# One layer on eight cores: down products moved into the fourth group's scan, and a gate transfer moved behind K's write

## The chip, the cores and the metric

The kernel runs on the 8 cores of one Trainium2 chip. Each core has TensorE (PE, the matrix engine), VectorE (DVE), ScalarE (ACT), GpSimdE (POOL), a queue engine SyncE (SP) and 16 DMA engines. The cores don't talk to each other; the metric is the device time in microseconds of the slowest core. Before the change it was 207.28 us (median of three runs, 207.03 to 207.59).

## The reference

The input x has 32 sequences, 128 channels and 2048 positions. First a long convolution along the positions (a state-space kernel K made of 64 complex modes for each channel, plus D times the input), masked behind each sequence's length; then a gated feed-forward layer whose products are of whole numbers from -127 to 127; then x is added:

```python
K = 2.0 * einsum('hn,hnl->hl', Ct, exp(P)).real     # P = dtA * position
y = irfft(rfft(x, n=2L) * rfft(K, n=2L))[..., :L] + x * D
y = y * (position < length)
x_flat = y.reshape(-1, 2048).astype(bfloat16)
qg, sg = dynamic_quant(x_flat, inv_gate)            # scale = max|row * inv| / 127, then round
qu, su = dynamic_quant(x_flat, inv_up)
gate = (qg @ w_gate.T) * sg * s_wgate               # w_gate, w_up: 1024 x 2048
up = (qu @ w_up.T) * su * s_wup
inter = clip(silu(gate) * up, -10, 10).astype(bfloat16)
qi, si = dynamic_quant(inter, inv_inter)
out = x + (qi @ w_down.T) * si * s_wdown            # w_down: 2048 x 1024
```

So the 2048 positions of one sequence and channel are one row of the feed-forward layer; the layer has 4096 rows and the three weights of 2 million numbers each are read by every core.

## The kernel before

Each core takes 16 channels, that is 512 rows, in four groups of 4 channels (`GROUPS`, `CPG`); one group is 128 rows, the height of a tile. The program of every engine is an order written out by hand, one list for each engine, and semaphores tie them together: an engine that waits holds up whatever stands behind it in its list.

For one group g the work is as follows.

- **Tables.** K is built once from the modes (line 455 writes it to device memory, "K's write"; its landing is `k_out`). `load_t(g)` (line 408) reads it back shifted, as a table of 512 KB. `make_d(g)` on POOL (600) or DVE builds the modes' powers, `high_c`/`low_c` cut them into a 16-bit value and its rest (`tab_c`), `turn_b(g)` (1476) transposes that on TensorE into `tab_b`, cut by `high_b` on ACT (724) and `low_b` on DVE (1141).
- **Input.** `load_x(g, c)` (398) brings 256 KB of x for channel c into a slot; `high_part` on ACT (703) and `low_part` on POOL or DVE (536, 1181) cut it into two 16-bit tiles. A slot is free again when the low part is done (`u_lo`).
- **Scan.** `states(g)` (1507) makes the inputs of seven blocks' states; six steps `double(g, n)` (1534) carry the state from block to block. Between two steps ACT writes `high_states` (728), then DVE `low_states` (1133).
- **Outputs of the convolution.** `within(g, c)` and `from_states(g, c)` (1546, 1569) write y, `y_rows` on ACT copies it out, `turn_y(g)` (1585) transposes it.
- **Rows.** `scaled`, `largest`, `scale` on DVE (1252 to 1274) find the scale of each row, ACT rounds the gate's half and POOL the up's half, `turn_q` transposes them and ACT's `turned_q` copies them to `qT`.
- **Feed-forward.** `gate_up(g, n)` (1616) makes 16 products of 128x512 for each of four halves (n = 0, 1 gate; 2, 3 up; `up_both` both up halves at once for group 0). DVE's `gate` and `up`, ACT's `silu` and POOL's `weighted` join them, `inner`, `largest_inner`, `scale_inner` on DVE and `rounded_inner` on ACT make the whole numbers, `turn_inner` transposes them, and `down(m, n)` (1674) makes 8 products for each of four pieces. DVE's `result(m, n)` (1328) scales a piece and adds the residual that `residual(m, n)` (414) has loaded; `store` sends it out.

The groups overlap: while the feed-forward part of one group runs, the scan of the next runs between its products. A scan step can stand inside a loop of products (`steps`, line 1640).

Weights come by POOL's DMA queue (q0 in the profile), which reads 32-bit numbers and writes bf16: `w_gate` in five transfers (two of four blocks, then two blocks; behind K's write two and four), `w_up` in four, `w_down` in five of which the last waits for rooms of tiles of group 1. Everything else comes by SP's queue (q1). `down(0, 0)` waits for all of `w_down`:

```python
            def down(m, n):
                if n == 0:
                    if m == 0:
                        pe.wait_ge(wd_in, 16 * 5)
```

Several tiles share a room. The transposed whole numbers `qiT_of` lie in `tab_t`, so in the kernel before the fourth group's table, read into `tab_t` too, waits for `dn_done` 4, the four down pieces of group 0. The PSUM banks (`s_ps`, `mm_ps`, `y_ps`, `tp_ps`) are shared in the same way: `dn_ps[0]` is `s_ps` and `mm_ps`, and `states(3)` writes `s_ps`.

Of the kernel before, what the change touches and what calls it, by code (L numbers as in the profile page):

```python
# [23 lines left out]
CPG = P // B  # L24
GROUPS = H // CPG
# [32 lines left out]
def program(nc, x_tok, x_conv, lens, params, d_row, w_gate, s_gate, w_up, s_up, w_down, s_down, inv_gate, inv_up,  # L58
            inv_inter, out):
    ctx = ExitStack()  # L60
    with ctx:
# [110 lines left out]
        SLOT = (0, 1, 2, 3, 4, 5, 6, 7, 0, 1, 8, 0, 1, 0, 1, 0)  # L172
# [10 lines left out]
        tab_t_of = [(tab_t1 if g == 1 else tab_t[:, :, :, :]).rearrange("p a b c -> p a (b c)").rearrange(  # L183
# [100 lines left out]
        dn_ps = [SS + MM] + [MM + YY] * (TAIL - 1) + [SS + MM, YY + SS + MM]  # L284
# [57 lines left out]
        x_in = [sem(f"x_in{s}") for s in range(2 * CPG + 1)]  # L342
# [54 lines left out]
        def _(sp):  # L397
            def load_x(g, c):

                n = CPG * g + c  # L400
                if SLOT[n] == 8:

                    sp.wait_ge(spread_done, ROWS)
                if slot_before(n) >= 0:
                    sp.wait_ge(u_lo, slot_before(n) + 1)
# [8 lines left out]
            def residual(m, n):  # L414
# [3 lines left out]
                elif n == 0:  # L418

                    sp.wait_ge(spread_done, SPREADS)  # L420
                elif n == 2:

                    sp.wait_ge(d_ready, GROUPS - 2)
# [72 lines left out]
        def _(pool):  # L496
# [62 lines left out]
            load_w(0, 8, 2)  # L559
# [91 lines left out]
            load_w(0, 10, 2)  # L651
# [32 lines left out]
            low_part(3, 3)  # L684
            weighted(1, 0)
            weighted(1, 1)
            rotation(3)
# [14 lines left out]
        def _(act):  # L702
# [161 lines left out]
            high_states(0, 4)  # L864
            high_c_half(1, 0, d1_ready, c1_hi)
            high_states(0, 5)
            high_states(0, 6)
            spread(1)
# [59 lines left out]
            high_b(3, 0)  # L928
            high_b(3, 1)
            rounded_gate(2)  # L930
            for n in range(4):
                high_states(3, n)
            turned_q(2, 0)
            for n in range(4, STATES):
                high_states(3, n)
# [20 lines left out]
        def _(dve):  # L956
# [442 lines left out]
            scaled(2, 0)  # L1399
            dve.wait_ge(qT_done, 8)  # L1400
# [3 lines left out]
            result(0, 0)  # L1404
            result(0, 1)
            low_b(3, 0)
            low_b(3, 1)
            largest(2, 0)
            scale(2, 0)
            largest(2, 1)  # L1410
            scale(2, 1)
            low_states(3, 0)
            result(0, 2)
            low_states(3, 1)
            result(0, 3)
            low_states(3, 2)
# [452 lines left out]
```

## Time and profile before

| | us |
|---|---|
| median of three runs | 207.28 |
| profiled execution | 208.5 |
| span of its slowest core (core 3) | 206.7 |
| spans of all cores | 196.8 to 206.7 |
| PE busy, share of the span | 180.2, 87% |
| DVE | 140.5, 68% |
| ACT | 91.7, 44% |
| POOL | 83.7, 40% |
| q0 (weights), share of 16 DMA engines | 40.4% |
| q1 (all else) | 32.5% |

The span is the time from a core's first to its last instruction; the profiled execution is longer by what lies around the span. TensorE is busy for most of it, but its matmuls are pipelined and a busy TensorE is not one at its peak. In the chain of waits (the chain that ended last) TensorE has 47% and DMA 26%; its largest single line is the landing of `w_down`, 17%. Of the time in 40 slices, the DMA engines are full in nearly all of the first 22 (up to 113 us), the granted clock of TensorE falls in slices 23 and 24, and in the last. "Idle before" in a row of a timeline is the time in which the engine stood still just before it, and what ended that.

### The profile page before, as it was taken

Reading aid. Unit: us, or ns where it says so; the run is one execution under the profiler, and the core shown is the slowest. Engines: PE = TensorE matmul, PEld = TensorE weight load, DVE = VectorE, ACT = ScalarE, POOL = GpSimd, SP = SyncE. Lnnn points to the kernel's source line nnn. Section 1 sums busy time; section 2 is a strip of 40 time slices with the busy share of each in tenths; the row PEclk is TensorE's granted clock in tenths of the full one; section 3 lists DMA queues with packets and bytes.
Section 4 is the critical chain, followed back from the end, with each engine's and each line's share of the span. In section 5 each row is a group of like instructions: output and inputs, shape, how many; then the busy total and the mean of one; then the engine's idle time right before and its main releaser. Section 6 shows DMA issues by size and latency. Waiting matters only on the chain.

```text
span 206.7 us, 3591 instructions; the slowest of 8 cores (196.8 to 206.7 us)
## 1 busy us (share of the span) xinstructions
PE 180.2 (87%) x1368; PEld 102.8 (50%) x1368; DVE 140.5 (68%) x295; ACT 91.7 (44%) x169; POOL 83.7 (40%) x106
## 2 busy tenths in 40 slices
PE   1999697969969999898896599998999999999980
PEld 0333184447545498355662256466744545544440
DVE  6999996965994322969939059955299956258550
ACT  2499963545676383246572313355601254310200
POOL 7649405203965935940562560300000070040970
PEclk9999999999999999999999669999999999999997
DMA  2999994999999999999999211886004795000565
GB/s 67 188 158 236 187 191 86 163 178 209 153 215 189 171 205 154 173 152 155 174 189 211 98 51 55 148 163 92 6 0 101 121 210 179 0 2 3 120 182 104
DMA packets 14711, 28.11 MB, mean 136 GB/s; under 512 B 1740, under 2 KB 4060, under 8 KB 14438
## 3 DMA queue, kind: packets, MB, share of 16 engines
q0 software_dynamic: 5344, 12.58, 40.4%
q1 hardware_dynamic: 9350, 15.29, 32.5%
q8 instruction: 11, 0.18, 0.3%
q14 instruction: 6, 0.05, 0.1%
HBM read 36.24 MB, written 4.22 MB: 196 GB/s over the span
## 4 chain that ended last, share of the span: by engine, by line
PE 47%; DMA 26%; DVE 10%; SPq 6%; ACT 4%; issue 4%; POOL 0%; POOLq 0%
DMA wd<-w_down 17%; PE y_ps L1635 10%; DMA inv_gu<-x_conv 9%; PE mm_ps L1635 7%; PE s_ps L1695 6%; PE y_ps L1695 3%; PE mm_ps L1695 3%; DVE amax L1265 3%; PE y_ps L1576 3%; PE y_ps L1563 3%; SPq L448 2%; PE tp_ps L1612 2%; PE s_ps L1635 2%; PE s_ps L1540 2%; SPq L406 2%
## 5 line engine op out<-in xcount | busy, mean ns | idle before, releaser
L648 POOL TENSOR_SCALAR xs<-xs,rs 128x2048 f32<-128x2048 f32 x4 | 7.9, 1970 | 50.6 <-DVE rs L1274 50.6
L1258 DVE TENSOR_TENSOR xs<-tp_ps,inv_gu 128x1024 f32<-128x1024 bf16 x16 | 18.6, 1218 | 9.3 <-PE tp_ps L1593 9.3
L1635 PE MATMUL y_ps<-wu,qT 128*128 128x512 bf16 x96 | 22.0, 379 | 0.0
L1635 PE MATMUL mm_ps<-wg,qT 128*128 128x512 bf16 x96 | 21.4, 379 | 0.0
L1265 DVE TENSOR_REDUCE amax<-xs 128x1 f32<-128x2048 f32 x8 | 18.2, 2276 | 0.0
L1695 PE MATMUL s_ps<-wd,tab_t 128*128 128x512 bf16 (+1 forms) x48 | 13.0, 435 | 4.4 <-DMA wd<-w_down 4.4
L770 ACT ACTIVATE qT<-tp_ps 128x1024 bf16<-128x1024 int16 x14 | 13.7, 1020 | 6.3 <-PE tp_ps L1612 6.1
L736 ACT ACTIVATE xst<-s_ps,sign 128x128 f16<-128x128 f32 x21 | 7.7, 365 | 18.2 <-PE s_ps L1540 16.5
L1136 DVE SCALAR_TENSOR_TENSOR xst<-s_ps,sign,xst 128x128 f16<-128x128 f32 x21 | 7.3, 347 | 11.8 <-ACT xst L736 11.8
L643 POOL TENSOR_TENSOR q_gate<-q_gate,sw_u 128x512 f32<-128x512 f32 x8 | 10.0, 1272 | 11.9 <-ACT q_gate L777 11.9
L1635 PEld LDWEIGHTS mm_ps<-wg,qT 128*128 128x128 bf16 x96 | 9.3, 98 | 10.6
L1635 PEld LDWEIGHTS y_ps<-wu,qT 128*128 128x128 bf16 x96 | 8.9, 97 | 9.5
L747 ACT ACTIVATE y<-y_ps 128x512 bf16<-128x512 f32 x16 | 9.3, 599 | 8.4 <-PE y_ps L1576 8.4
L753 ACT ACTIVATE xs<-xs,rs 128x2048 f32<-128x2048 f32 x3 | 6.0, 2002 | 14.8 <-DVE rs L1274 14.8
L1540 PEld LDWEIGHTS s_ps<-xst,lam 128*128 128x128 f16 x216 | 7.0, 96 | 10.3 <-issue 9.8
L1695 PE MATMUL mm_ps<-wd,tab_t 128*128 128x512 bf16 (+1 forms) x56 | 12.0, 364 | 0.0
L1540 PE MATMUL s_ps<-xst,lam 128*128 128x32 f16 x216 | 8.1, 176 | 3.8 <-DVE xst L1136 3.6
L1695 PEld LDWEIGHTS s_ps<-wd,tab_t 128*128 128x128 bf16 x48 | 5.4, 114 | 11.9 <-DMA wd<-w_down 4.9
L1713 PE MATMUL tp_ps<-wd,pick 10*128 10x512 f32 x8 | 7.4, 1072 | 4.3 <-DMA wd<-s_down 4.3
L1563 PE MATMUL y_ps<-u,tab_t 128*128 128x512 f16 x36 | 9.7, 378 | 0.9 <-ACT y L747 0.9
L1576 PE MATMUL y_ps<-xst,tab_c 128*128 128x224 f16 x72 | 8.6, 259 | 1.9 <-issue 1.9
L708 ACT ACTIVATE u<-x_stage 128x512 f16<-128x512 f32 x9 | 5.4, 624 | 10.4 <-DMA x_stage<-x_conv 10.4
(245 smaller groups left out, 399.2 us busy)
## 6 DMA issues: line engine op xcount, KB each, us to landing
wu<-w_up POOLq DMA_DIRECT2D x4, 1024.0 KB, 42.0
wg<-w_gate POOLq DMA_DIRECT2D x3, 1024.0 KB, 18.4
wd<-w_down POOLq DMA_DIRECT2D x3, 1024.0 KB, 26.1
x_stage<-x_conv SPq DMA_DIRECT2D x9, 256.0 KB, 9.7
inv_gu<-x_tok SPq DMA_DIRECT2D x2, 1024.0 KB, 10.5
out<-inv_gu SPq DMA_DIRECT2D x7, 256.0 KB, 4.1
tab_t<-kpad SPq DMA_DIRECT2D x3, 512.0 KB, 6.3
qT<-x_conv SPq DMA_DIRECT2D x4, 256.0 KB, 9.7
```

Of the source, the lines that this page charges most:

```text
L643: pool.tensor_tensor(out=gate, in0=gate, in1=sw_u[:, part], op=ALU.mult).then_inc(weighed, 1)
L648: pool.tensor_scalar(xs[:, 1, :], xs[:, 1, :], rs[:, 1:2], ROUND, ALU.mult, ALU.add).then_inc(t_ready[1], 1)
L736: act.activation(xst_of[g][:, 0, :, B * a:B * b], s_of[g][:, :, B * a:B * b], ACT.Copy, scale=sign[:, 0:1]).then_inc(x_hi[g % 2], 1)
L747: act.activation(y[:, :, c, :], y_ps[:, c % 2, :].rearrange("p (i b) -> p i b", b=B), ACT.Copy, scale=1.0 / KSCALE).then_inc(y_ready, 1)
L770: act.activation(qT[:, n // 2, 8 * (n % 2):8 * (n % 2) + 8, :].rearrange("p k t -> p (k t)"), qT_ps[i][n].bitcast(I16), ACT.Copy).then_inc ...
L1258: last = dve.tensor_tensor(out=xs[:, g, part], in0=tp_ps[:, half, :], in1=inv_gu[:, g, part], op=ALU.mult)
L1265: dve.tensor_reduce(amax[:, g:g + 1], xs[:, g, :], axis=AX.X, op=ALU.max, apply_absolute_value=True).then_inc(amax_ready, 1)
L1540: last = pe.matmul(s_of[g][:, c, B * n + B:B * n + 2 * B], lam_of[g][:, w, c, :, :].rearrange("p f n -> p (f n)"), xst_of[g][:, v, c, B * ...
L1563: pe.matmul(y_ps[:, s, :], tab_t_g[:, c, 0:P, w], u[:, c, v, :], start=(w == 0 and v == 0), stop=False, skip_group_check=True)
L1576: last = pe.matmul(blocks(y_ps[:, s, :], 2 + odd, STATES), tab_c[:, c, w, P * odd:P * odd + P], xst[:, v, c, :].rearrange("p (k b) -> p k ...
L1635: last = pe.matmul(gu_ps[m][n], qT[:, g, k, :], w[:, k, 512 * half:512 * half + 512], start=(k == 0), stop=(k == NB - 1))
L1695: last = pe.matmul(dn_ps[m][n][:, 0:width], qiT_of[m % 2][:, k, :], wd[:, k, first:first + width], start=(k == 0), stop=(k == KIN - 1))
```

## The change

Seven edits belong together.

1. On TensorE, `down(0, 0)` and `down(0, 1)` move from behind `gate_up(1, 1)` to behind `gate_up(1, 2)`, with two scan steps inside them; `down(0, 2)` and `down(0, 3)` move behind `turn_q(2, 1)`. `turn_b(3)` and `states(3)` move ahead, and the sixth step moves into `gate_up(1, 3)`. `dn_ps[0]` becomes `mm_ps` for all four pieces, so `s_ps` is free for `states(3)`, which now waits for the copies of the transposed whole numbers (`qiT_sb`) and not for results.
2. The table of group 3 is read into `d_last`, as that of group 1 is, and so no longer waits for the down products but for `make_d(3)`.
3. The last two inputs of group 3 get slots of their own, in `xo` (the room of residual pieces 0 and 1), and all four inputs of that group are issued when `states(2)` is done.
4. The residual pieces of group 0 are issued behind that table; pieces 0 and 1 wait until POOL's two last low parts have read the slots.
5. On DVE, `low_b(3)` moves ahead of `scaled(2, 1)` and the gates, the two reductions of group 2 and the first two results stand between scan steps, and results 2 and 3 behind `scale_inner(1)`. On ACT, `high_c(3)`, the last high parts and `high_b(3)` move ahead. On POOL, `rotation(3)` moves ahead of `weighted(1)`.
6. The third gate transfer (blocks 8 to 11), before in two halves on either side of K's write, is one transfer behind it.
7. In the first group's scan the spread of constant row 12 moves one step ahead, on TensorE and ACT.

No product is added or left out. The core of the diff, the lists of ACT and DVE cut:

```diff
-        SLOT = (0, 1, 2, 3, 4, 5, 6, 7, 0, 1, 8, 0, 1, 0, 1, 0)
+        x_slots += [xo[:, n, :] for n in range(2)]
+        SLOT = (0, 1, 2, 3, 4, 5, 6, 7, 0, 1, 8, 0, 1, 0, 9, 10)
...
-        tab_t_of = [(tab_t1 if g == 1 else tab_t[:, :, :, :]).rearrange("p a b c -> p a (b c)").rearrange(
+        tab_t_of = [(tab_t1 if g % 2 else tab_t[:, :, :, :]).rearrange("p a b c -> p a (b c)").rearrange(
...
-        dn_ps = [SS + MM] + [MM + YY] * (TAIL - 1) + [SS + MM, YY + SS + MM]
+        dn_ps = [MM + MM] + [MM + YY] * (TAIL - 1) + [SS + MM, YY + SS + MM]
...
                 if m > 0:
                     sp.wait_ge(o_out[n], 16 * m)
-                elif n == 0:
-
-                    sp.wait_ge(spread_done, SPREADS)
+                elif n < 2:
+
+                    sp.wait_ge(u_lo, 3 * CPG + 3 + n)
...
             load_x(2, CPG - 1)
-            residual(0, 0)
-            residual(0, 1)
+            sp.wait_ge(s_done, 3 * CPG)
             for c in range(CPG):
                 load_x(3, c)
-            residual(0, 2)
-            residual(0, 3)
+            sp.wait_ge(d_ready, GROUPS - 2)
+            load_t(3)
+            for n in range(4):
+                residual(0, n)
             store(0, 0)
             store(0, 1)
-
-            sp.wait_ge(dn_done, 4)
-            load_t(3)
...
             load_w(0, 4)
-            load_w(0, 8, 2)
...
             pool.wait_ge(k_out, 16)
-            load_w(0, 10, 2)
+            load_w(0, 8)
             load_w(0, 12)
...
             low_part(3, 3)
+            rotation(3)
             weighted(1, 0)
             weighted(1, 1)
-            rotation(3)
...
             y_rows(2, 3)
+            high_c(3)
             turned_q(1, 1)
             rounded_inner(0)
-            high_c(3)
-            turned_inner(0)
             high_part(3, 2)
             high_part(3, 3)
+            turned_inner(0)
+            high_b(3, 0)
+            high_b(3, 1)
             silu(1, 0)
...
             scaled(2, 0)
+            low_b(3, 0)
+            low_b(3, 1)
             dve.wait_ge(qT_done, 8)
             scaled(2, 1)
...
                 if g == 3:
 
-                    pe.wait_ge(o_ready, 2)
+                    pe.wait_ge(qiT_sb, 2)
...
+                if m == 1:
+                    pe.wait_ge(o_ready, 4)
...
-                if m == 0 and n >= 2:
-
-                    pe.wait_ge(g_scaled, n + 1)
+                if m == 0 and n < 2:
+
+                    pe.wait_ge(g_scaled, n + 3)
+                elif m == 0:
+
+                    pe.wait_ge(o_ready, n - 1)
```

In rows the change reads as follows (engine order as built; line, operation, written tile <- read tiles, size, count). TensorE before, from `gate_up(1, 1)` on (L1635 with `wg`), the down products L1695, `turn_b(3)` L1500, `states(3)` L1528, scan steps L1540:

```order
L1635 MATMUL mm_ps<-wg,qT 128x512 x16
L1695 MATMUL s_ps<-wd,tab_t 128x512 x16
L1500 MATMUL y_ps<-xst,tab_c 128x128 x24
L1695 MATMUL mm_ps<-wd,tab_t 128x512 x16
L1528 MATMUL s_ps<-u,tab_b 128x224 x24
L1635 MATMUL y_ps<-wu,qT 128x512 x4
L1540 MATMUL s_ps<-xst,lam 128x32 x12
```

and after the change, from the same place on (`turn_b(3)` now stands just ahead of these rows; the lines of the same functions are 5 to 10 further down):

```order
L1640 MATMUL mm_ps<-wg,qT 128x512 x16
L1533 MATMUL s_ps<-u,tab_b 128x224 x24
L1640 MATMUL y_ps<-wu,qT 128x512 x6
L1545 MATMUL s_ps<-xst,lam 128x32 x12
L1640 MATMUL y_ps<-wu,qT 128x512 x10
L1705 MATMUL mm_ps<-wd,tab_t 128x512
L1545 MATMUL s_ps<-xst,lam 128x32 x12
L1705 MATMUL mm_ps<-wd,tab_t 128x512 x10
L1545 MATMUL s_ps<-xst,lam 128x32 x12
L1705 MATMUL mm_ps<-wd,tab_t 128x512 x5
```

The first product with `wd` moved behind `states(3)`, a whole up half and a scan step. SP's queue before, behind the first two tables (x slots `x_stage`, residual pieces `xo` and `z_room`, table `tab_t`):

```order
L410 DMA tab_t<-kpad 128x4x512
L406 DMA x_stage<-x_conv 128x512
L424 DMA xo<-x_tok 128x512 x2
L406 DMA x_stage<-x_conv 128x512 x4
L424 DMA z_room<-x_tok 128x512 x2
L432 DMA out<-xo 128x512 x2
L410 DMA tab_t<-kpad 128x4x512
```

and now:

```order
L414 DMA tab_t<-kpad 128x4x512
L410 DMA x_stage<-x_conv 128x512 x3
L410 DMA xo<-x_conv 128x512 x2
L414 DMA d_last<-kpad 128x4x512
L428 DMA xo<-x_tok 128x512 x2
L428 DMA z_room<-x_tok 128x512 x2
L436 DMA out<-xo 128x512 x2
```

The inputs of the fourth group and its table moved ahead of the residual pieces and of the first stores.

## Rows read from the trace of the kernel before

**Rows 1.** Cores: span and mean granted TensorE clock
```profile
core 2: 206.5 us, clock 0.990
core 3: 206.7 us, clock 0.977
```

**Rows 2.** Chain of waits, 79 to 131 us: start us, us, what
```profile
81.09 35.04 DMA wd<-w_down
```

**Rows 3.** PE timeline, core 3: start us, us, engine, line, op, count, [idle before <-releaser]
```profile
108.14 3.62 PE L1635 MATMUL mm_ps<-wg,qT 128*128 128x512 bf16 x16
116.17 6.57 PE L1695 MATMUL s_ps<-wd,tab_t 128*128 128x512 bf16 x16 [4.41 <-DMA wd<-w_down]
122.58 1.50 PE L1500 MATMUL y_ps<-xst,tab_c 128*128 128x128 f16 x24
...
127.38 2.46 PE L1528 MATMUL s_ps<-u,tab_b 128*128 128x224 f16 x24
```

**Rows 4.** PE timeline, core 4: its first down products
```profile
112.20 3.63 PE L1695 MATMUL s_ps<-wd,tab_t 128*128 128x512 bf16 x16 [2.81 <-DMA wd<-w_down]
```

**Rows 5.** PE timeline, core 6: its first down products
```profile
113.42 6.51 PE L1695 MATMUL s_ps<-wd,tab_t 128*128 128x512 bf16 x16 [3.25 <-DMA wd<-w_down]
```

**Rows 6.** A stretch of core 3: length, engines' busy us, PEclk, DMA, GB/s
```profile
103.35:148.69 45.34, 39.69 (x331) 23.37 (x329) 26.45 (x41) 19.63 (x30) 12.75 (x10) 0.92 0.57 115
```

**Rows 7.** PE timeline, core 3: first step of the first scan
```profile
34.10 0.45 PE L1540 MATMUL s_ps<-xst,lam 128*128 128x32 f16 x12 [1.07 <-DVE xst L1136]
```

**Rows 8.** POOL timeline, core 3: make_d(3), low_c(3), the last low part
```profile
88.01 2.37 POOL L616 TENSOR_TENSOR tab_b<-tab_b,d_last 128x1024 f32<-128x1024 f32 x1
...
107.10 2.14 POOL L633 TENSOR_TENSOR tab_c<-tab_b,tab_c 128x1024 f16<-128x1024 f32 x1 [1.86 <-ACT tab_c L721]
...
116.67 1.16 POOL L542 TENSOR_TENSOR u<-x_stage,u 128x512 f16<-128x512 f32 x1 [2.58 <-ACT u L708]
```

**Rows 9.** ACT timeline, core 3: two high parts
```profile
32.68 0.63 ACT L708 ACTIVATE wd<-inv_gu 128x512 f16<-128x512 f32 x1 [1.31 <-DMA inv_gu<-x_conv]
...
115.96 0.63 ACT L708 ACTIVATE u<-x_stage 128x512 f16<-128x512 f32 x1 [3.17 <-DMA x_stage<-x_conv]
```

**Rows 10.** DVE timeline, core 3: group 2's multiplications, one of its reductions
```profile
107.52 4.62 DVE L1258 TENSOR_TENSOR xs<-tp_ps,inv_gu 128x1024 f32<-128x1024 bf16 x4 [3.18 <-PE tp_ps L1593]
...
125.38 2.27 DVE L1265 TENSOR_REDUCE amax<-xs 128x1 f32<-128x2048 f32 x1
```

**Rows 11.** PE timeline, core 0: first step of the first scan
```profile
32.83 0.45 PE L1540 MATMUL s_ps<-xst,lam 128*128 128x32 f16 x12 [0.29 <-DVE xst L1136]
```

**Rows 12.** DMA issue of K's write: KB, us from issue to landing
```profile
kpad<-q_gate SPq DMA_DIRECT2D x1, 16.0 KB, 3.6
```

**Rows 13.** DMA queue, 95 to 100 us: packets, MB, share of 16 engines
```profile
q0 software_dynamic: 215, 0.80, 101.3%
```

**Rows 14.** DMA queues, 45 to 50 us
```profile
q0 software_dynamic: 282, 0.57, 77.3%
q1 hardware_dynamic: 280, 0.50, 32.2%
```

**Rows 15.** DMA queues, 65 to 70 us
```profile
q0 software_dynamic: 229, 0.46, 65.9%
q1 hardware_dynamic: 231, 0.41, 40.8%
```

**Rows 16.** DMA queues, 55 to 60 us, a table load among them
```profile
q0 software_dynamic: 317, 0.64, 77.2%
q1 hardware_dynamic: 309, 0.32, 26.8%
```

**Rows 17.** DMA queue, 130 to 132 us: the fourth group's table load alone
```profile
q1 hardware_dynamic: 197, 0.20, 102.6%
```

**Rows 18.** PE timeline, core 2: its first down products
```profile
117.46 5.06 PE L1695 MATMUL s_ps<-wd,tab_t 128*128 128x512 bf16 x16 [4.95 <-DMA wd<-w_down]
```

**Rows 19.** DMA issue of a residual piece, 105.2 to 106 us
```profile
z_room<-x_tok SPq DMA_DIRECT2D x1, 256.0 KB, 12.1
```

More of the change, by code:

```diff
@@ L341, in program @@
         tt_in = [sem(f"tt_in{s}") for s in range(2)]
-        x_in = [sem(f"x_in{s}") for s in range(2 * CPG + 1)]
+        x_in = [sem(f"x_in{s}") for s in range(2 * CPG + 3)]
         d_step = sem("d_step")
@@ L403, in load_x @@
                     sp.wait_ge(spread_done, ROWS)
+                if SLOT[n] > 8:
+                    sp.wait_ge(spread_done, SPREADS)
                 if slot_before(n) >= 0:
@@ L864, in _ @@
             high_states(0, 4)
+            spread(1)
             high_c_half(1, 0, d1_ready, c1_hi)
@@ L867, in _ @@
             high_states(0, 6)
-            spread(1)
             high_c_half(1, 1, d1_ready, c1_hi)
@@ L919, in _ @@
             y_rows(2, 3)
+            high_c(3)
             turned_q(1, 1)
             rounded_inner(0)
-            high_c(3)
-            turned_inner(0)
             high_part(3, 2)
             high_part(3, 3)
+            turned_inner(0)
+            high_b(3, 0)
+            high_b(3, 1)
             silu(1, 0)
             silu(1, 1)
-            high_b(3, 0)
-            high_b(3, 1)
+            high_states(3, 0)
+            high_states(3, 1)
             rounded_gate(2)
[L931 to L935, printed above, removed]
+            high_states(3, 2)
+            high_states(3, 3)
+            turned_q(2, 0, 0, 1)
+            high_states(3, 4)
+            turned_q(2, 0, 1, 2)
+            high_states(3, 5)
+            high_states(3, 6)
             turned_q(2, 1)
@@ L1403, in _ @@
             gate(1, 1)
[L1404 to L1407, printed above, removed]
+            low_states(3, 0)
             largest(2, 0)
             scale(2, 0)
+            low_states(3, 1)
             largest(2, 1)
             scale(2, 1)
[L1412 to L1415, printed above, removed]
             low_states(3, 2)
+            result(0, 0)
             low_states(3, 3)
             up(1, 0)
+            low_states(3, 4)
+            result(0, 1)
             inner(1, 0)
-            low_states(3, 4)
             low_states(3, 5)
@@ L1428, in _ @@
             scale_inner(1)
+            result(0, 2)
+            result(0, 3)
             dve.wait_ge(qiT_done, 4)
@@ L1633, in gate_up @@
                     if m == 0 and n == 0 and k % 4 == 0:
-                        pe.wait_ge(wg_in[k // 4], 32 if k == 8 else 16)
+                        pe.wait_ge(wg_in[k // 4], 16)
                     last = pe.matmul(gu_ps[m][n], qT[:, g, k, :],
@@ L1672, in _, with down @@
             TURN_AT = KIN - 4
-            def down(m, n):
+            def down(m, n, steps={}):
                 if n == 0:
@@ L1696, in down @@
                                      start=(k == 0), stop=(k == KIN - 1))
+                    if k in steps:
+                        double(*steps[k])
                 last.then_inc(dn_done, 1)
@@ L1745, in _ @@
             double(0, 3)
+            spread(12, 13)
+            double(0, 4)
             within(0, 0)
-            double(0, 4)
+            double(0, 5)
             within(0, 1)
-            double(0, 5)
-            spread(12, 13)
             from_states(0, 0)
@@ L1791, in _ @@
             turn_inner(0)
+            turn_b(3)
             gate_up(1, 1)
-            down(0, 0)
-            down(0, 1)
-            turn_b(3)
+            states(3)
+            gate_up(1, 2, {5: (3, 0)})
+            down(0, 0, {0: (3, 1)})
+            down(0, 1, {2: (3, 2)})
+            turn_q(2, 0)
+            gate_up(1, 3, {0: (3, 3), 7: (3, 4), 14: (3, 5)})
+            turn_q(2, 1)
             down(0, 2)
             down(0, 3)
-            states(3)
-            gate_up(1, 2, {3: (3, 0), 9: (3, 1), 15: (3, 2)})
-            turn_q(2, 0)
-            gate_up(1, 3, {2: (3, 3), 10: (3, 4)})
-            turn_q(2, 1)
             within(3, 0)
-            double(3, 5)
             within(3, 1)
```

## The prediction, on record before the changed kernel ran

> **What bounds the kernel now.** I read the spans of the cores first, then the chain of waits, then TensorE's timeline, then the DMA queues. The spans show which core sets the time: core 3 with 206.7 us, core 2 just behind it [rows 1]. The profiled execution took 208.5 us, so 1.8 us lie around the span of its slowest core; the median of the runs shown is 207.28, 1.2 us less. I work in the profile's own microseconds and take the difference off the median. The chain has one piece that is not computing: the last quarter piece of `w_down`, issued at 81.09, lands 35.04 us later [rows 2]. TensorE's timeline shows what that does. `gate_up(1, 1)` ends at 111.76, the first down products wait 4.41 us for the weight, and then their 16 matmuls take 6.57 us, where 16 matmuls of the same shape took 3.62 just before [rows 3]. So the wait costs twice: 4.41 us of idleness and 2.95 us at the lower of the clock's two levels, 7.36 us together.
>
> The other cores tell when the clock falls. On core 4 TensorE idled 2.81 us at this place and the same 16 matmuls took 3.63 us, on core 6 it idled 3.25 us and they took 6.51 [rows 4, 5]. An idle gap of 2.8 us cost only itself here, one of 3.25 us cost some 2.9 us more.
>
> From the start of `gate_up(1, 0)` to the start of `turn_y(3)`, where the order of the change joins the old one again, 45.34 us pass, of which TensorE is busy 39.69 [rows 6]. Without the 4.41 us the idleness left in this stretch is 45.34 - 39.69 - 4.41 = 1.24 us. Behind it the order on all engines is the old one, and TensorE's work is dense, so a gain here reaches the end whole.
>
> **The change part by part.**
>
> *Down products moved.* No matmul is added or removed. `turn_b(3)`, `states(3)`, `gate_up(1, 2)` and the first scan step now stand between `gate_up(1, 1)` and `down(0, 0)`. A row's last 0.16 us lies under the next row, so I count 1.34, 2.30 and 3.46 us from the rows with 1.50, 2.46 and 3.62 [rows 3], and 0.30 for the step (0.45 [rows 7], less the same overlap): 7.4 us. TensorE then asks for `w_down` at 111.6 (111.76 less 0.16) + 7.4 = 119.0 on core 3, if these pieces are ready. They are: `turn_b(3)` needs `low_c(3)`, which ended at 107.10 + 2.14 = 109.24 and now comes nearly 2 us earlier, because ACT's `high_c(3)` moved ahead of the two turned copies that kept POOL waiting 1.86 us [rows 8]. `states(3)` needs the fourth group's low parts; they came last at 116.67 + 1.16 = 117.8, because the last transfer of x kept ACT waiting 3.17 us until 115.96 [rows 8, 9]. With slots of their own these transfers start when `states(2)` is done, before the up products of group 0, and POOL gets to the low parts right behind `low_c(3)`: 107.4 + 2 x 1.16 = 109.7. DVE's `low_b(3)` moved ahead of `scaled(2, 1)` and both gates: `scaled(2, 0)` is the first half of four multiplications that began at 107.52 and took 4.62 us [rows 10], so it ends at 109.83, and `low_b(3)` about a microsecond later, while `gate_up(1, 1)`, behind `turn_b(3)`, runs to 113. So nothing but the weight should hold TensorE here.
>
> *The scan's steps among the products.* Each step waits for ACT and then DVE. DVE now does its two reductions of 2.27 us between steps [rows 10], and ACT its rounding beside them. Between the first and second step TensorE has 11 matmuls (2.4 us at 0.216), which hides the first reduction; between the second and third it has 10 (2.16 us) against a reduction and a low part, which leaves it some 0.5 us short. The bounds are 0 and, if nothing hid the reductions, 2 x 2.27 = 4.5 us. I take 1.24 us for all small waits of the stretch, as before, since these are the same steps with as much TensorE work between them.
>
> *K's write and the gate weights.* Half a third transfer of `w_gate` leaves the time before K's write. What it frees: core 3's ACT waited 1.31 us for the last x of group 1 at 32.68 [rows 9], and the first scan step 1.07 us for DVE; on core 0 the same step waited 0.29 us [rows 7, 11], which is the chain's own latency. The difference, 0.78 us, goes if x lands earlier; bounds 0 (core 2's front was bound otherwise) and 1.3. K's write was issued behind the x transfers and took 3.6 us to land [rows 12]; with them out of the way I take 1.4 us less (0 to 1.6), and all later transfers start that much earlier. The spread of constant row 12, on TensorE now before `double(0, 4)`, I cost at nothing: DVE's part of that step covers it, and uncovered it would be the one matmul's own time.
>
> *When the weight lands.* This term decides. From K's write on the DMA engines are full until the last piece of `w_down`. Alone, the weights' queue moves 0.80 MB in 5 us [rows 13], 0.16 MB per us. Beside x transfers it moves 0.57 MB while 0.50 MB of the others pass, or 0.46 beside 0.41 [rows 14, 15]: the others cost 0.46 to 0.83 MB of weights per MB, 0.64 in the middle. Beside a table load it lost 0.16 MB (1.0 us) while 309 small packets passed [rows 16]; a table of 0.52 MB is 512 of them (197 packets made 0.20 MB [rows 17]), so 1.7 us. Alone such a table needs 5.2 us (0.20 MB in 2 us), the upper bound; 0 the lower. Then: half a gate transfer, 0.52 MB, put behind K's write, +3.3; the fourth group's table, now read as soon as `make_d(3)` ends on POOL at 88.01 + 2.37 = 90.4 [rows 8] and so ahead of the landing, +1.7; the four residual pieces (1.05 MB, 0.68 MB of weights) out from before the landing, -4.2 (3.0 to 5.4); but issued at about 108 to 110, behind the low parts, most of them (0.9 of 1.05 MB) pass before 119 and come back, +3.6; earlier start, -1.4. Sum +3.0 us, so 119.1 on core 3 against an asking time of 119.0 - 0.8 = 118.2: late by 0.9, of which the 0.5 us that the third step waits anyway hides a part; 0.4 us remain. No clock falls at such a gap.
>
> *Core 3:* 206.7 - 7.36 - 0.78 + 0.4 = 199.0. *Core 2:* it idled 4.95 us and its products took 5.06 [rows 18], so it can give 4.95 + 1.43 = 6.38; no gain in front; its weight lands at 120.5, asked for at about 119.75; 206.5 - 6.38 + 0.25 = 200.4. Core 2 is then the slowest, 6.3 us below 206.7. The profiled execution would be 202.2, the median 207.28 - 6.3 = 201.0.
>
> **The rivals.**
>
> *The weight is late and the clock falls again.* The table load takes 5.2 us from the weights instead of 1.7. For it: alone it is slow, 1 KB a packet [rows 17]. Against: beside weights it cost far less [rows 16]. The landing is 122.6 on core 3, the gap 4.4 us: 206.7 - 8.14 + 4.4 - 0.5 + 2.95 = 205.4, so 206.0 for the median.
>
> *The weight is in time on every core, and no core's front is late.* Then core 3's 206.7 - 8.14 = 198.6 is the slowest, 199.2 for the median. For it: core 2's late front is one execution's.
>
> *Slower.* Place: the table load and the x transfers of group 4, now in the queue beside `w_down`, 90 to 116 us. Mechanism: the two queues take turns packet by packet, and if a turn of a 1 KB packet takes as long as one of the weights' large packets (5 us / 215 [rows 13]), 512 turns cost 11.9 us instead of 1.7. The landing is then 129.3, the gap 11.1: 206.7 - 8.14 + 11.1 - 0.5 + 2.95 = 212.1, so 212.7. It becomes slower than before as soon as the weight lands 7.8 us later on core 3 than it did (gap 5.7, where 5.7 - 0.5 + 2.95 eats 8.14). For it: 282 packets of one queue stand beside 280 of the other [rows 14]. The Trainium skill ("DMA: Bandwidth & Descriptors", "Queues, rings and completion order") says that each DMA engine goes round the queues that have work, a packet at a time; the counts agree. Against: the weights lost 20%, not half, beside 309 such packets [rows 16], so a turn of a small packet is short.
>
> *The residual holds DVE.* `result(0, 0)` now stands between scan steps and waits for a residual piece issued only behind `low_part(3, 2)`, at about 108; such a piece took 12.1 us to land at this load [rows 19], 120, and it is wanted at about 122. A landing later than that holds the scan by the same amount; I put this into the late cases.
>
> **How the numbers follow.** Forecast (weight late by at most 2.5 us, 200.0 to 202.5): 0.50. In time everywhere (198.3 to 200.0): 0.20. Late, the clock falls (202.5 to 207): 0.20, of which 0.03 end within 0.3% of before. Slower: 0.10, of which 0.01 within 0.3%. About 0.3% (0.6 us) is what a measurement of this kernel can tell from no change. So faster 0.87, same 0.04, slower 0.09. The range reaches from 198.3 to 205.4 and leaves out the slower case, the late end of the clock's and a little below; the forecast's own range is 200.0 to 202.5.
>
> **What would show it.** Right: in the new profile the first down group follows the scan's first step with a gap under 1.5 us on the slow cores, its 16 matmuls run at 0.216 us each, no slice of TensorE's clock falls behind the first, `states(3)` starts right behind `gate_up(1, 1)`, and the first x wait of ACT at 32 us is gone. Wrong: `w_down` landing after 121 with TensorE waiting over 3 us for it and a slice at the lower clock; `states(3)` or `turn_b(3)` waiting for ACT, DVE or POOL; a residual ending a wait of DVE; or waits of over 1 us between scan steps, which would put the reductions where I counted nothing.

## The result

The changed kernel takes 200.16 us (median of four executions, 199.77 to 201.91), the kernel before 207.44 beside it; the ratio is 0.9668 (95% interval 0.9609 to 0.9727). The prediction was 201.0 us. Executions in which one half of the chip took clearly longer at a lower granted clock, or which took over 1.5% more than the fastest of their kernel, are left out of the ratios; the medians count every execution.

The profiled execution took 200.29 us. The spans of the new slowest core, of the two that [rows 1] show of before, and of the next slowest:

```profile
core 1: 198.7 us, clock 0.989
core 2: 196.7 us, clock 0.995
core 3: 195.2 us, clock 0.996
core 4: 198.4 us, clock 0.998
```

The eight spans lie between 195.2 and 198.7 us, where they lay between 196.8 and 206.7. TensorE is busy for 178.8 us (180.2 before), DVE 140.2, ACT 91.9, POOL 83.0; in the chain that ended last TensorE has 62% (47%) and DMA 1% (26%). The granted clock and the DMA engines in 40 slices of core 1:

```profile
PEclk9999999999996999999999999999999999999999
DMA  2999964999999999999999992113802574000244
```

The low clock of before behind the wait for `w_down` is gone. A single low slice is left, the thirteenth, on this core and at another place; it is taken up below. The prediction had said that no slice would fall behind the first, so this sign of it was missed.

TensorE of core 3 through the changed order (start us, us, line, operation, count, [idle before]), which answers to [rows 3]:

```profile
106.90 3.62 PE L1640 MATMUL mm_ps<-wg,qT 128*128 128x512 bf16 x16
110.35 2.46 PE L1533 MATMUL s_ps<-u,tab_b 128*128 128x224 f16 x24
...
113.94 0.46 PE L1545 MATMUL s_ps<-xst,lam 128*128 128x32 f16 x12
114.25 2.32 PE L1640 MATMUL y_ps<-wu,qT 128*128 128x512 bf16 x10
116.99 0.39 PE L1705 MATMUL mm_ps<-wd,tab_t 128*128 128x512 bf16 x1 [0.43 <-DMA wd<-w_down]
117.22 0.45 PE L1545 MATMUL s_ps<-xst,lam 128*128 128x32 f16 x12
117.52 2.32 PE L1705 MATMUL mm_ps<-wd,tab_t 128*128 128x512 bf16 x10
...
126.30 0.45 PE L1545 MATMUL s_ps<-xst,lam 128*128 128x32 f16 x12 [0.35 <-DVE xst L1141]
```

`states(3)` (L1533) starts where `gate_up(1, 1)` ends, the wait for the weight is 0.43 us instead of 4.41, and the down products run at the full rate (ten in 2.32 us), as they do on all eight cores. The same stretch as in [rows 6], from `gate_up(1, 0)` to `turn_y(3)`:

```profile
100.76:138.58 37.82, 36.60 (x332) 22.87 (x329) 26.01 (x41) 18.92 (x29) 12.69 (x10) 1.00 0.59 136
```

It has shrunk from 45.34 to 37.82 us. On the mean of the eight cores it fell from 43.59 to 38.29, and the front, up to the start of `gate_up(1, 0)`, from 102.91 to 101.97. So 5.3 of the mean core's 6.4 us (203.4 to 196.9) come from the stretch, 0.9 from the front, the rest from the end.

### The profile page after: what moved, and what is told of

Read it like the earlier page. It is cut to its first block, busy times and chain, and to the rows that moved or that the text cites. A ratio compares the mean times of both kernels' runs of the same rounds, so it can differ in the third digit from the quotient of the medians.

```text
span 198.7 us, 3592 instructions; the slowest of 8 cores (195.2 to 198.7 us)
## 1 busy us (share of the span) xinstructions
PE 178.8 (90%) x1368; PEld 102.9 (52%) x1368; DVE 140.2 (71%) x295; ACT 91.9 (46%) x169; POOL 83.0 (42%) x105
## 4 chain that ended last, share of the span: by engine, by line
PE 62%; DVE 24%; issue 5%; ACT 5%; DMA 1%
PE mm_ps L1640 10%; PE y_ps L1640 7%; PE mm_ps L1705 6%; PE y_ps L1568 5%; DVE amax L1270 4%; PE y_ps L1581 4%; PE s_ps L1533 4%; PE y_ps L1705 3%; PE s_ps L1705 3%; DVE xs L1263 3%; PE s_ps L1640 3%; PE mm_ps L1505 3%; PE tp_ps L1617 3%; PE y_ps L1571 2%; PE s_ps L1545 2%
## 5 line engine op out<-in xcount | busy, mean ns | idle before, releaser
L1705 PE MATMUL mm_ps<-wd,tab_t 128*128 128x512 bf16 (+1 forms) x72 | 16.0, 367 | 0.0
L1705 PEld LDWEIGHTS mm_ps<-wd,tab_t 128*128 128x128 bf16 x72 | 6.8, 98 | 6.7 <-DMA wd<-w_down 0.3
L778 ACT ACTIVATE q_gate<-q_gate 128x512 f32<-128x512 f32 x8 | 5.0, 631 | 10.4 <-DVE q_gate L1287 10.3
L1640 PE MATMUL s_ps<-wg,qT 128*128 128x512 bf16 x32 | 9.2, 435 | 0.3 <-issue 0.3
L613 POOL TENSOR_TENSOR wd<-z_room 128x1024 f32<-128x1024 f32 x2 | 3.8, 1924 | 12.6 <-DVE wd L1155 12.6
```

The costliest lines, as they stand in the source:

```text
L1640: last = pe.matmul(gu_ps[m][n], qT[:, g, k, :], w[:, k, 512 * half:512 * half + 512], start=(k == 0), stop=(k == NB - 1))
L1705: last = pe.matmul(dn_ps[m][n][:, 0:width], qiT_of[m % 2][:, k, :], wd[:, k, first:first + width], start=(k == 0), stop=(k == KIN - 1))
```

## Experiments

Landings of `w_down` are worked out as the issue of its last piece plus its longest time to landing; on core 0 of before and of after:

```profile
L510 POOL DMA_DIRECT2D wd<-w_down x5: 566/716/776, 66.3 to 78.4; - x5
DMA to landing us min/median/max: 23.6/27.2/32.3
```

```profile
L512 POOL DMA_DIRECT2D wd<-w_down x5: 561/716/772, 67.0 to 78.5; - x5
DMA to landing us min/median/max: 27.9/31.9/39.6
```

That is 110.7 and 118.1. "Mean landing" below is the mean of eight cores in one execution; it was 115.1 before and 118.6 after. Single cores differ by several us from one execution to the next, so a shift of the mean below about 1 us is not read as an effect. The kernel before took 206.56 to 207.78 us beside the different versions, so versions are compared by their ratios to it.

### The down products back in their old place

```diff
+            down(0, 0)
+            down(0, 1)
             ...
-            gate_up(1, 2, {5: (3, 0)})
-            down(0, 0, {0: (3, 1)})
-            down(0, 1, {2: (3, 2)})
+            gate_up(1, 2, {3: (3, 0), 9: (3, 1), 15: (3, 2)})
```

> The changed kernel with down(0, 0) and down(0, 1) put back directly behind gate_up(1, 1) and their two scan steps into gate_up(1, 2); all else stays changed. Theory (the order of TensorE around the weight's landing makes the gain): TensorE asks for w_down at about 110 to 112 and waits 6 to 8 us on every core, the clock falls behind it, and the kernel is at 206 to 210 us, no faster than the kernel before. Rival (the emptier front and the other rooms and transfers make the gain): 200 to 203 us.

Measured: 211.67 us, ratio to before 1.0177 (1.0141 to 1.0213). TensorE of its slowest core, 6:

```profile
108.44 3.40 PE L1640 MATMUL mm_ps<-wg,qT 128*128 128x512 bf16 x15
120.34 6.18 PE L1705 MATMUL mm_ps<-wd,tab_t 128*128 128x512 bf16 x16 [8.50 <-DMA wd<-w_down]
...
132.58 0.45 PE L1545 MATMUL s_ps<-xst,lam 128*128 128x32 f16 x12 [1.07 <-DVE xst L1141]
```

All cores wait 4.0 to 8.5 us and all run the products behind the wait at the lower clock (16 in 5.2 to 6.3 us). Without the move the other edits make the kernel slower than before. One reason is that they bring the weight later (mean landing 118.7). Another is that DVE's list stayed in the changed order: on every core two scan steps now wait 1.07 us each for DVE, where no step of that scan waits over 0.35 in the changed kernel. Between the ratios lie 5 points, about 10 us. On the mean core the stretch is 49.1 us instead of 38.3: 5.7 us more of waiting for the weight, 2.2 of clock, 2.1 of those two waits. So the move is worth some 8 us by the weight alone, more than the 7.36 us that the old wait cost, because it also pays for the later landing. The expected 206 to 210 us was too low by what the scan steps lost.

### The old wait filled with products that nobody reads

```diff
+            for n in range(20):
+                pe.matmul(y_ps[:, 1, :], ident[:, :], wg[:, 0, 0:512], start=True, stop=True, ...)
             down(0, 0)
```

> The kernel before with 20 matmuls of 128x512 on constant data, whose sums nobody reads, between gate_up(1, 1) and down(0, 0): 4.3 us of TensorE work put into the wait for w_down. Theory (the wait costs twice, by idleness and by the lower clock behind it): on the slow cores the idle gap shrinks from 4.4 to 5.0 us to under 1 us, the clock does not fall, the 16 matmuls behind it take 3.6 us and not 5.1 to 6.6, and the time falls by 1.4 to 2.9 us, to 204.5 to 206. Rival (the slow matmuls behind the landing have another cause, such as the DMA's last writes): the 16 matmuls stay at 5 us or more and the time stays at 207.4.

This is the kernel before with 20 idle matmuls. Measured: 205.8 us, ratio 0.9894 (0.9864 to 0.9923). Core 5:

```profile
111.65 4.48 PE L1794 MATMUL y_ps<-wg,ident 128*128 128x512 bf16 x20
117.09 3.63 PE L1695 MATMUL s_ps<-wd,tab_t 128*128 128x512 bf16 x16 [0.96 <-DMA wd<-w_down]
```

On five cores the wait still ends with the landing, 0.3 to 1.4 us behind the idle products, on three these cover it; the 16 products take 3.62 to 3.63 us on all eight cores. The clock alone was worth some 2 us of the old kernel's time, as expected, and the rival (another cause of the slow products) is out.

### The gate transfer alone, and its undoing

The kernel before with edit 6 alone:

```diff
-            load_w(0, 8, 2)
             ...
             pool.wait_ge(k_out, 16)
-            load_w(0, 10, 2)
+            load_w(0, 8)
```

> The kernel before with one edit alone: the third gate transfer in one piece behind K's write. Theory: the front gains 0.8 us at most, and since w_down sets the end and its queue now holds half a gate transfer more, w_down lands 1 to 2 us later than before; the time is 208 to 209.5 us, slower than before by 0.3 to 1%. Rival (the emptier front helps by itself): 205.5 to 206.7 us.

Measured: 209.88 us, ratio 1.0093 (1.0066 to 1.012). Core 0:

```profile
92.94 0.63 PE L1650 MATMUL y_ps<-wu,qT 128*128 128x512 bf16 x1 [4.00 <-DMA wu<-w_up]
118.06 5.31 PE L1694 MATMUL s_ps<-wd,tab_t 128*128 128x512 bf16 x16 [2.56 <-DMA wd<-w_down]
```

The half transfer delays all that is queued behind it on POOL's queue: `w_down` by 2.5 us on the mean, and `w_up` too, which TensorE waited for on seven cores, for 1.1 to 4.0 us. That second wait is one that the prediction had not named. The landing and the time both came a little later than expected (1 to 2 us, 208 to 209.5). In front the edit does what it was made for: the first scan step waits 0.29 us on seven of eight cores, where it waited 0.29 to 2.42 us before.

The changed kernel with edit 6 undone:

> The changed kernel with one edit undone: the third gate transfer again in two halves on either side of K's write. Theory (the gain is the hidden wait for w_down; the gate transfer's place gives 0.8 us in front and delays w_down by 3.3 - 1.4 = 1.9 us): the first scan step comes about 0.8 us later on most cores, w_down lands about 2 us earlier and its waits of 0.4 to 2.0 us vanish; the time stays within 0.8 us of the changed kernel's 200.2, at 199.6 to 201.0. Rival (a large part of the gain comes from the emptier DMA queue ahead of K's write): 202.5 us or more.

Measured: 202.5 us, ratio 0.9731 (0.9677 to 0.9786). No core waits for `w_down` (mean landing 113.95), and the stretch is 37.48 us on the mean. But the front is late again, by 1.0 us on the mean (102.92); on the slowest core, 1, `gate_up(1, 0)` starts at 105.34. ACT and TensorE of core 1:

```profile
33.60 0.63 ACT L710 ACTIVATE wd<-inv_gu 128x512 f16<-128x512 f32 x1 [1.01 <-DMA inv_gu<-x_conv]
```

```profile
35.02 0.45 PE L1546 MATMUL s_ps<-xst,lam 128*128 128x32 f16 x12 [2.42 <-DVE xst L1142]
```

So edit 6 gains about 1 us in front and costs 0.8 in the stretch (38.29 less 37.48). What it gains in the time is not shown: the ratio is higher than the changed kernel's two (0.9668, and 0.9695 below), but the intervals overlap. The expectation had the right direction for the landing, which moved 4 us and not 2; the time came out above its 199.6 to 201.0.

### The table and the residual pieces behind the weight

In the changed kernel SP waits for the last piece of `w_down` before it reads the table, before it reads the residual pieces, or before both:

```diff
-            sp.wait_ge(d_ready, GROUPS - 2)
-            load_t(3)
             for n in range(4):
                 residual(0, n)
+            sp.wait_ge(wd_in, 16 * 5)
+            sp.wait_ge(d_ready, GROUPS - 2)
+            load_t(3)
```

> The changed kernel, with the fourth group's table read only once the last piece of w_down has landed. Theory (the prediction's price: 512 small packets cost the weights 1.7 us): w_down lands 1.2 to 2.2 us earlier on each core (115.3 to 118.8 instead of 116.9 to 120.2), the waits of the first down group (0.4 to 2.0 us) fall below 0.5 on all cores, and the time stays within 1 us of the changed kernel's 200.2 (199.2 to 200.5), since its slowest core had no such wait. Rival (the small packets cost the weights nothing): the landing stays where it was and the waits too. Rival (equal turns): the landing comes some 10 us earlier.

> The changed kernel, with the four residual pieces of the first two result tiles read only once the last piece of w_down has landed. Theory (the prediction's price: 0.9 MB of residuals passed beside the weight and cost it 3.6 us): w_down lands 2.5 to 4 us earlier on each core, near 114 to 117, no core waits for it, but the first residual lands only at about 118 to 121 and DVE's first result, wanted at about 121, holds the scan by at most 2 us: 199.5 to 202. Rival (the residuals cost the weight next to nothing, 0 to 1 us): the landing hardly moves and the waits of 0.4 to 2.0 us stay.

> The changed kernel with the residual pieces and the fourth group's table read behind the landing of w_down, without idle matmuls. Theory: the waits of 0.4 to 2.0 us for w_down go on all cores, the time keeps the spread that the front gives it: median 199.0 to 200.0. Rival (the waits for w_down were not on the slowest core in most executions): the time of the changed kernel, 200.0 to 200.5.

| read behind the landing | us | ratio | mean landing | waits for `w_down` |
|---|---|---|---|---|
| nothing (after) | 200.16 | 0.9668 | 118.6 | 0 to 1.99 on 8 cores |
| nothing (after once more, below) | 199.91 | 0.9695 | 118.0 | 0 to 1.79 |
| table | 201.01 | 0.9712 | 116.65 | 0 to 1.82 |
| residual pieces | 200.02 | 0.9700 | 117.3 | 0 to 0.43 |
| both | 200.24 | 0.9665 | 114.1 | none |

The transfers of the changed kernel were profiled three times (after twice, and in the version with idle matmuls alone, below): 118.6, 118.0 and 117.45, on the mean 118.0. With both reads behind the weight the mean landing was 114.1 and, with idle matmuls, 113.65. So both together cost 4.2 us of landing (5.3 was reckoned). The table's 512 packets alone cost 1.4 us (1.7 was reckoned, equal turns would have made 11.9), the residual pieces alone 0.8 (3.6 was reckoned). The single prices are hardly above the spread of 1.1 us between the three, and they don't add up to 4.2, so how the cost divides is not settled. That a small packet's turn is short agrees with the rows of before [rows 16]; the Trainium skill ("DMA: Bandwidth & Descriptors", "Queues, rings and completion order") has each engine go round its queues packet by packet, and by these landings 512 such turns cost nowhere near the 11.9 us that turns of a large packet's length would. Of the expectations, the table's landing was met, its wait on one core (1.82 us) and its time (201.01) were not. The residual's landing moved far less than the expected 2.5 to 4 us, as its rival had it, but the waits fell all the same, and its time was met. With both behind the weight the waits went as expected, and the time, 200.24, fell just outside the expected 199.0 to 200.0 and into the rival's range. The ratios can't be told from the changed kernel's: without a wait for the weight the stretch takes 37.3 to 37.5 us on every core, and what still sets the slowest core lies elsewhere.

### Half a gate transfer in the pause before K's write

The third gate transfer in two halves, the first issued when the last x of group 1 has landed:

```diff
+            pool.wait_ge(x_in[7], 16)
+            load_w(0, 8, 2)
             pool.wait_ge(k_out, 16)
-            load_w(0, 8)
+            load_w(0, 10, 2)
             ...
```

> The changed kernel, with the third gate transfer in two halves again, the first half issued when the last x piece of group 1 has landed (in the pause before K's write), the second behind K's write. Theory (what hurt in front was the half passing beside x; in the pause it costs nothing): the first scan step keeps its 0.29 us on all cores, w_down lands 1.5 to 3.3 us earlier than in the changed kernel (115 to 118), no core waits for it by more than 0.5 us, and the time is 198.5 to 200.2. Rival (the pause is too short and the half holds K's write): K's write lands up to 3 us later, gate_up(1, 0) or the first scan step of group 1 moves back with it, and the time is 201 to 203.

Measured: 208.67 us, ratio 1.0091 (1.0058 to 1.0125). Core 5:

```profile
45.17 1.46 PE L1570 MATMUL y_ps<-u,tab_t 128*128 128x512 f16 x3 [5.26 <-DMA tab_t<-kpad]
...
62.92 3.78 PE L1734 MATMUL s_ps<-xo,xs 128*128 128x512 f32 x4 [4.96 <-ACT inv_gu L802]
```

The first scan step kept its 0.29 us on all cores and no core waited for `w_down`, as the theory said. But the half transfer now stands before the first table read of K: TensorE waits 2 to 5 us for that table on five cores, and on all cores ACT gets x of group 2 late behind it (the second row waits for ACT, which had waited 4.04 us for x just before). The rival had a delay at the right place, but K's write took 3.1 us longer to land on one core and at most 1.0 on the others, and its 201 to 203 us were 6 to 8 us too low. With the table behind the weight as well:

> Both edits: half a gate transfer in the pause before K's write, and the fourth group's table behind the landing of w_down. Theory (the two prices add): w_down lands 3 to 5 us earlier than in the changed kernel, no wait for it anywhere, and the time equals that of the version with the first edit alone within 0.5 us (198.3 to 200.0), as w_down then no longer ends anything on any core. Rival (the table, read later, is late for the fourth group's results): a wait of over 1 us for it on DVE or TensorE behind 130 us, and 200 to 202.

Measured: ratio 1.003 (0.9987 to 1.0072), which is 207.4 us beside the 206.82 of the kernel before; the median of all 13 executions is 209.61. No core waited for `w_down` (mean landing 112.4), but the later table doesn't give back what the front loses, and 198.3 to 200.0 was far off, as both expectations here started from a front without that loss.

### Idle matmuls before the gate's first products

On the slowest core of after the low slice of the clock stands here (TensorE, core 1):

```profile
45.28 0.54 PE L1581 MATMUL y_ps<-xst,tab_c 128*128 128x224 f16 x4 [1.92 <-issue]
...
58.99 0.62 PE L1617 MATMUL y_ps<-ident,xs 128*128 128x128 bf16 x8 [1.07 <-ACT xs L760]
60.02 0.62 PE L1617 MATMUL y_ps<-ident,xs 128*128 128x128 bf16 x8 [0.42 <-ACT xs L760]
60.98 3.39 PE L1640 MATMUL s_ps<-wg,qT 128*128 128x512 bf16 x8 [0.33 <-issue]
```

Eight gate products took 3.39 us (granted clock 0.56 in the first 1.8 us, 0.50 behind) where they take 1.89 on other cores, behind three short waits; cores 2, 3, 5 and 7 had the same three and kept the clock.

```diff
                     if g == 0 and i == 0:
+                        pe.wait_ge(wg_in[0], 16)
+                        for _ in range((4, 1)[half]):
+                            pe.matmul(y_ps[:, 1, :], ident[:, :], wg[:, 0, 0:512], start=True, stop=True, ...)
                         pe.wait_ge(t_first, half + 1)
```

> The changed kernel, with five idle matmuls (their product is never read) where TensorE waits 1.07 and 0.42 us for ACT's first rounded rows at about 58 us. Theory (on the slowest core of the changed kernel the clock fell behind these waits, and the first eight gate products took 3.39 us instead of 1.89): the fall is gone on all cores, and the executions whose slowest core had it are 1.0 to 1.5 us shorter: median 199.0 to 200.0, none over 201. Rival (the fall came from the earlier pauses of that core, or the slowest core was late for another reason): the same spread as the changed kernel, 199.8 to 202, median 200 to 200.5.

> The changed kernel with the five idle matmuls and with both the residual pieces and the fourth group's table read only behind the landing of w_down. Theory (the prices of the two single edits add: 1.9 and 1.3 us of landing on the mean of the cores): the mean landing is 115 to 115.8 instead of 118.6, no core waits for w_down by over 0.3 us, and the median is 198.3 to 199.5. Rival (a residual that lands at 119 to 122 holds DVE's first result, or the table of the fourth group its products): waits of over 1 us behind 120 us and 200 to 202.

> The changed kernel once more, beside the three versions of it on the same chip. Theory (each core draws its late front and its clock fall anew in each execution): median 199.8 to 200.8, another core than core 1 may be the slowest, and the mean landing of w_down is 117.8 to 119.2. Rival (core 1 is slow for a reason of its own): core 1 is again the slowest in most executions.

| | us | ratio | lowest, highest |
|---|---|---|---|
| after once more | 199.91 | 0.9695 (0.9652 to 0.9738) | 199.49, 201.57 |
| with five idle matmuls | 199.38 | 0.9675 (0.9631 to 0.9720) | 198.76, 200.79 |
| and table and residuals behind the weight | 199.55 | 0.9668 (0.9630 to 0.9705) | 198.91, 200.26 |

In the second profile of after the fall stood on core 4, again the slowest (198.1 us); core 1 of the filled version, with the same pause at 45 us, shows none:

```profile
59.58 3.57 PE L1640 MATMUL s_ps<-wg,qT 128*128 128x512 bf16 x8 [0.33 <-issue]
```

```profile
44.83 0.54 PE L1581 MATMUL y_ps<-xst,tab_c 128*128 128x224 f16 x4 [1.93 <-issue]
...
57.30 1.03 PE L1611 MATMUL y_ps<-wg,ident 128*128 128x512 bf16 x4
58.53 0.62 PE L1621 MATMUL y_ps<-ident,xs 128*128 128x128 bf16 x8 [0.21 <-ACT xs L760]
...
60.53 1.89 PE L1644 MATMUL s_ps<-wg,qT 128*128 128x512 bf16 x8 [0.33 <-issue]
```

In the five profiles with this front, the new order and no filling (after twice, and the three with the table, the residuals or both late) the fall stood on exactly one core each, in four of them the slowest; in the one with the down products in their old place it stood on two. That is 7 of 48 cores, always with an "issue" pause of 0.6 us or more at 43 to 45 us (other cores with such a pause kept the clock); in the two filled profiles it stood on none of 16. That fits the theory but is not proof: of 7 falls on 64 cores, none would lie among the 16 by chance in one case of eight (0.12). In time the filling can't be told from none: 199.63 on the mean of 12 executions with it, 199.90 of 11 without. Table, residuals and filling together give the least spread in the table; their mean span over all cores and counted executions is 196.1 us, as with both late and no filling, against 196.8 and 196.5 for the changed kernel. No version here beats the changed kernel beyond doubt. The expected times of the first two rows were met. The third's 199.55 lies just above its 198.3 to 199.5, though its landing came sooner than expected (113.65, not 115 to 115.8): the prices didn't simply add. That filled and unfilled would lie apart in time was not met.

## Why the prediction came out as it did

**The stretch.** The step that carries the forecast held. On core 3 it was to lose 4.41 us of waiting and 2.95 of clock and to get back 0.4 for a late weight: 45.34 - 7.36 + 0.4 = 38.4. It measured 37.82. TensorE's busy time in it fell by 39.69 - 36.60 = 3.09 us (2.95 reckoned, the clock), and its waits beside the one for the weight are 37.82 - 36.60 - 0.43 = 0.79 us (1.24 reckoned). The filled version shows the clock's part by itself, the version with the products in their old place the whole. Where no core waits for the weight, the stretch is 37.3 to 37.5 us on all of them; so of the 0.43 us that core 3 waited, 0.3 reached the end of the stretch, and a part was hidden, as argued.

**The asking time.** 15.65 us after the start of `gate_up(1, 0)` were reckoned (119.0 less 103.35); it was 116.99 - 0.43 - 100.76 = 15.80. So the pieces between were ready, as argued. POOL's last two low parts began at 104.71 (107.4 was reckoned, and 104.8 with the front's 2.59 us taken off), and DVE's first results ran without a wait for a residual:

```profile
104.71 2.27 POOL L544 TENSOR_TENSOR u<-xo,u 128x512 f16<-128x512 f32 x2
```

```profile
119.23 0.76 DVE L1345 SCALAR_TENSOR_TENSOR mm_ps<-mm_ps,sc_i,sw_d 128x512 f32<-128x512 f32 x1
120.03 0.69 DVE L1355 TENSOR_TENSOR xo<-mm_ps,xo 128x512 f32<-128x512 f32 x1
```

These answer to [rows 8, 10]. A residual that holds DVE did not occur.

**The landing of the weight.** The sum, +3.0 us, is the mean's (+3.5 in the first profile, +2.9 in the second, +2.4 with idle matmuls), but not the cores' it was worked out for: 116.1 became 116.9 on core 3 (119.1 reckoned), 117.4 became 118.5 on core 2 (120.5 reckoned), while cores 0, 4 and 6, whose weight had come at 110.7 to 113.4, got it 5 to 8 us later. Taking one core's landing as a fixed starting point was the mistake: the landings of before were spread over 7 us, those of after over 3. Two terms were mis-sized: the residual pieces' return (3.6, by itself 0.8, and with the table 4.2 where 5.3 was reckoned), and the gate's half net of the earlier start (1.9, alone 2.5, undone 4.1). These errors have opposite signs, so that the sum fits is partly luck; the term of -4.2 was not tested by itself. One effect of the half transfer was put at nothing: it delays `w_up` as well, and core 4 waited 1.60 us for that.

**The front.** 0.78 us were given to core 3 and nothing to core 2. The two things named were there: ACT's wait for x of group 1 at 32 us [rows 9] is gone and K's write lands sooner [rows 12] (core 3: 1.6 us instead of 3.6, where 2.2 were reckoned).

```profile
30.74 1.14 ACT L709 ACTIVATE wd<-inv_gu 128x512 f16<-128x512 f32 x2
```

```profile
kpad<-q_gate SPq DMA_DIRECT2D x1, 16.0 KB, 1.6
```

But core 3's `gate_up(1, 0)` started 2.59 us earlier, core 2's 1.56: on core 3 a pause of 1.92 us ("issue") at 45.5 us had gone too. Such a pause stands on changing cores, mostly those whose front is late.

**Who is slowest.** Core 2 was to end last with 200.4; it ended at 196.7, with its front 1.56 us earlier (nothing was reckoned), its stretch 6.85 us shorter (6.13 was reckoned) and its end 1.4 us shorter. Core 1 ended last, which the prediction didn't work out: its stretch gave 7.37 us, but its front had not gained (its pause at 45.28 and the clock fall above cost it 1.92 and 1.5 us). Core 4 came next, for two waits for weights:

```profile
89.77 1.47 PE L1656 MATMUL y_ps<-wu,qT 128*128 128x512 bf16 x6 [1.60 <-DMA wu<-w_up]
...
120.20 0.39 PE L1705 MATMUL mm_ps<-wd,tab_t 128*128 128x512 bf16 x1 [1.99 <-DMA wd<-w_down]
```

In the ten timed executions of the changed kernel the slowest core was 0, 1, 2, 3, 4, 5 or 7. The forecast gave 201.0 for core 2's gain; the 0.8 us between it and 200.16 are the difference of errors of both signs (core 2's front and landing against it, core 1's pause and clock for it), so its nearness is partly luck. The rivals: the clock did not fall behind the weight on any core, and packets did not take equal turns. "In time everywhere" foresaw 199.2; the two versions in which the weight was in time on every core took 199.55 and 200.24, since a late front then set the slowest core. Of the signs that were to show the prediction right, the gap under 1.5 us held on the cores that had been slow, but cores 0 and 4 waited 1.62 and 1.99.

**The end.** The prediction let a gain in the stretch reach the end whole. From `turn_y(3)` to the end core 3 took 58.01 us before and 56.62 after, 1.4 less, and core 2 58.03 and 56.64; the other six cores took 56.3 to 56.9 before. That is not the changed order; it is where the last stores landed, on core 3 4.2 us after their issue before and 2.7 after:

```profile
out<-inv_gu SPq DMA_DIRECT2D x2, 128.0 KB, 4.2
```

```profile
out<-inv_gu SPq DMA_DIRECT2D x2, 128.0 KB, 2.7
```

So the profiled execution of before (208.5 us against a median of 207.28) held 1.4 us on cores 2 and 3 that, by these rows, had nothing to do with the change.

## What to carry to other kernels

A wait that a row shows costs twice where the clock falls behind it, and moving independent work ahead of it gained both here, more than the transfer's own delay took back. A half transfer's place in a queue is worth as much as its bytes: in three places here the same 0.52 MB cost 1 us of x in front, 2 to 4 us of the weights' landing behind, or 8 us in the pause that a table needed. With eight cores the time is a maximum over draws: work out a gain for each core, with the spread of its landings, and expect the slowest to be another one afterwards.

## What the runs showed of the hardware that was not expected

The end of a core's work goes with its neighbour's: before, cores 2 and 3 reached `turn_y(3)` within 0.3 us of each other, and their last stores took 4.4 and 4.2 us to land where core 0's took 2.8. Over the pairs 0 and 1, 2 and 3, 4 and 5, 6 and 7 of all fourteen profiles the same shows: in the four pairs that were at most 0.25 us apart these stores took 3.4 to 4.4 us on both cores, in the five that were 0.4 to 0.6 us apart 2.9 to 3.3, in the six up to 1 us apart 2.7 to 3.2, and in the 41 over 1 us apart 2.6 to 3.0, but for two cores (3.4 and 4.0). That the two disturb each other fits this; no run set the distance on purpose.

TensorE's clock fell on some cores behind waits of 1.07, 0.42 and 0.33 us that came close together, and not on others with the same three waits; on before it never fell there. A single wait of 2.81 us had left it up [rows 4]. So the length of a wait alone doesn't decide it; what else does, these runs leave open.

The "issue" pause of up to 1.93 us at 42 to 46 us has no releaser in any view. No experiment aimed at it; it stays open.
